# Skip products of the first tile on ScalarE, and the reciprocal rms spread ahead of residual and weights' copy

### What does this kernel compute?

```python
xn = rmsnorm(x, EPS_OUT)                      # x * rsqrt(mean(x*x) + eps)
zxbcdt = xn @ w_in                            # z, xbc, dt
xc = silu(conv4(xbc) + conv_b)                # xh (512 wide, 8 heads of 64), B, C
y = y_diag + y_off + d_skip[:, None] * xh     # chunked scan; the last term is the skip product
g = rmsnorm(y * silu(z), EPS_GATE) * norm_w
h = x + g @ w_out                             # x here is the residual
a = h + square(relu(rmsnorm(h) @ w_fc)) @ w_proj
x1 = layernorm(x + a)
f = silu((x1 @ w1.T) * s1) * ((x1 @ w2.T) * s2)
f = gelu((f @ h1.T) * sh1)
f = gelu((f @ h2.T) * sh2)
out = layernorm(x1 + (f @ w3.T) * s3)
```

### Which lines change?

Two things change. In tile 0, the skip products of chunks 2 and 3 are taken from GpSimd and formed by ScalarE, one activation with a scale per head, eight per chunk; a new semaphore tells VectorE. The counts of the old semaphore shift by two. On SyncE, in tiles 1 to 6, the transposed input's load and the spread of the reciprocal rms come first; then SyncE waits until the spread has landed, and issues the residual's load and the copy of the weights behind it.

```diff
@@ SyncE
                 def tile(i, at, at_x, at_xT, at_out, piece, half, next_half):
-                    load_residual(i, at)
                     if at_xT is not None:
                         load_xT(i + 1, at_xT)
                         spread_rstd(i + 1)
+                        sp.wait_ge(s_rsl, 16 * i + 16)
+                    load_residual(i, at)
                     copy_piece(piece)
                     load_half(2 * i + 1, half)
@@ ScalarE
                 def rows(w, i, c):
                     b = item(w, f"xt{c}")
-                    ge(act, s_skip, CH * i + c - 1)
+                    if w is w_first:
+                        ge(act, s_skip, c - 1)
+                    else:
+                        ge(act, s_skip, CH * i + c - 3)
                     nc.scalar.activation(xt[:, c % 2, :], b[:], ACT.Copy).then_inc(s_ad, 1)
+
+                def first_skip(w, c):
+
+                    act.wait_ge(s_ad, w.act(f"xt{c}") + 1 + ACT_BANKS)
+                    act.wait_ge(s_di, w.dve(f"yT{c - 2}") + 1)
+                    for n in range(HEADS):
+                        hs = slice(n * HDIM, (n + 1) * HDIM)
+                        ins = nc.scalar.activation(y[:, c % 2, hs], xt[:, c % 2, hs], ACT.Copy, scale=dskip_b[:, n:n + 1])
+                    ins.then_inc(s_skip0, 1)
...
                         softplus(step, w)
+                    if not mlp:
+                        first_skip(w, 2)
                     decays(w, i, 3)
...
                     gate_rms(step, w, i, 1)
+                    if not mlp:
+                        first_skip(w, 3)
                     if more:
                         xbc(w, i + 1, 3)
@@ GpSimd
-                    make_skip(w, i, 2)
+                    if mlp:
+                        make_skip(w, i, 2)
                     if mlp:
                         m_lo_part(i - 1, 4)
-                    make_skip(w, i, 3)
+                    if mlp:
+                        make_skip(w, i, 3)
@@ VectorE
                 def y_diag(step, w, i, c):
...
-                    dve.wait_ge(s_skip, CH * i + c + 1)
+                    if w is w_first and c >= 2:
+                        dve.wait_ge(s_skip0, c - 1)
+                    else:
+                        dve.wait_ge(s_skip, CH * i + c + 1 - (0 if w is w_first else 2))
```

### What did one profiled run look like?

The page is one execution under the profiler, slowest core; times in us unless marked ns, Lnnn a source line. Parts: engine busy times, 40 slices in busy tenths (PEclk is TensorE's granted clock), DMA queues, the critical chain, the costliest instruction groups (busy, mean ns, idle before and its releaser), DMA issues.

```text
span 1236.5 us, 19222 instructions
## 1 busy us (share of the span) xinstructions
PE 1206.6 (98%) x6524; PEld 1014.8 (82%) x6524; DVE 775.1 (63%) x1356; ACT 646.5 (52%) x1213; POOL 232.5 (19%) x210
## 2 busy tenths in 40 slices
PE   8899999999999999999999999999999999999996
PEld 6678888888888878788888888888888888888886
DVE  6898888889898888855525326345363362543623
ACT  6788888878787878756224124142141231422420
POOL 0526153534434261610000000000000000000000
PEclk9999999999999999999999999999999999999999
DMA  8112121212213131134400101001001010010000
GB/s 298 63 64 91 65 90 58 75 61 79 91 57 112 57 89 64 65 126 170 192 1 1 34 1 34 0 0 34 0 0 34 0 34 0 0 34 0 18 1 18
DMA packets 31128, 68.37 MB, mean 55 GB/s; under 512 B 3952, under 2 KB 22512, under 8 KB 29168
## 3 DMA queue, kind: packets, MB, share of 16 engines
q1 hardware_dynamic: 31088, 67.84, 15.8%
HBM read 59.43 MB, written 22.03 MB: 66 GB/s over the span
## 4 chain that ended last, share of the span: by engine, by line
issue 53%; POOL 0%; DVE 0%; POOLq 0%; DVEq 0%
POOL rsv_b L1863 0%; DVE o_sb L1933 0%; POOLq L1861 0%; DVEq L1704 0%; POOL rsv L235 0%; POOLq L440 0%
## 5 line engine op out<-in xcount | busy, mean ns | idle before, releaser
L1849 ACT ACTIVATE full<-bank,scale 128x512 f32<-128x512 f32 x128 | 88.3, 690 | 383.9 <-PE bank L1754 383.9
L1754 PE MATMUL bank<-hB_lo,h_sb 128*128 128x512 f32 x512 | 200.2, 391 | 0.0
L1754 PE MATMUL bank<-hB_hi,h_sb 128*128 128x512 f32 x512 | 199.6, 390 | 0.0
L1754 PE MATMUL bank<-hA_hi,h_sb 128*128 128x512 f32 x512 | 199.3, 389 | 0.0
L1754 PE MATMUL bank<-hA_lo,h_sb 128*128 128x512 f32 x512 | 199.2, 389 | 0.0
L1909 DVE CAST hA_hi<-full 128x512 fp32r<-128x512 f32 x64 | 27.3, 427 | 185.7 <-ACT full L1849 185.7
L1863 POOL TENSOR_TENSOR rsv_b<-mv_b,eps 128x4 f32<-128x4 f32 x8 | 10.7, 1343 | 624.3 <-DVE mv_b L187 624.3
L1754 PEld LDWEIGHTS bank<-hA_hi,h_sb 128*128 128x128 f32 x512 | 96.1, 188 | 20.1
L1754 PEld LDWEIGHTS bank<-hA_lo,h_sb 128*128 128x128 f32 x512 | 96.1, 188 | 20.1
L1754 PEld LDWEIGHTS bank<-hB_hi,h_sb 128*128 128x128 f32 x512 | 96.3, 188 | 19.2
L1754 PEld LDWEIGHTS bank<-hB_lo,h_sb 128*128 128x128 f32 x512 | 96.2, 188 | 19.1
(11 more groups left out here) (227 smaller groups left out, 2990.5 us busy)
## 6 DMA issues: line engine op xcount, KB each, us to landing
chk_xh<-w_ffn SPq DMA_DIRECT2D x16, 704.0 KB, 4.1
ffn_raw<-w_ffn SPq DMA_DIRECT2D x8, 1408.0 KB, 7.6
h_sb<-ffn_raw SPq DMA_DIRECT2D x2, 4096.0 KB, 19.0
xT<-x_t SPq DMA_DIRECT2D x8, 512.0 KB, 4.6
x_res<-x SPq DMA_DIRECT2D x8, 512.0 KB, 3.8
x_rows<-x SPq DMA_DIRECT2D x8, 512.0 KB, 3.3
x_in<-x_rows SPq DMA_DIRECT2D x8, 512.0 KB, 4.5
x_in<-x SPq DMA_DIRECT2D x7, 512.0 KB, 4.6
```

What stands on the lines that cost most here:

```text
L1754: ins = pe.matmul(o, a_, b_, start=first and n == 0, stop=last and n == 1, skip_group_check=True)
L1849: nc.scalar.activation(full[:, n % FULL, :], b[:], ACT.Gelu, scale=scale[:, 1 + n // KH, n % KH:n % KH + 1]).then_inc(s_gd, 1)
```

### How fast was the old version?

| | |
|---|---|
| median of three runs | 1238.65 us |
| profiled execution's own time / its span | 1238.24 us / 1236.5 us |
| PE busy (share of the span) | 1206.6 us (98%) |
| DVE busy | 775.1 us (63%) |
| ACT busy | 646.5 us (52%) |
| POOL busy | 232.5 us (19%) |

### What happened to the run time?

The kernel needs nearly the same time, 0.48% less.

The change takes 1233.67 us (median of seven runs, 1230.34 to 1234.56) where the kernel before took 1238.65 us (1235.75 to 1243.4). The ratio is 0.9952, with a 95% interval from 0.9937 to 0.9968: by the medians the kernel is 5.0 us faster. The profiled execution took 1233.7 us.

A forecast was written before the change was run, and what follows sets the result against it. TensorE was taken to set the pace in tiles 1 to 6, held up by VectorE idling for the spread; 1238.65 - 6.2 (idle time removed) + 0.9 (ScalarE in tile 0) = 1233.4 us, range 1229.0 to 1238.0.

The forecast's parts named there:

- the two waits of TensorE's weight loads for VectorE: Weight loads wait 5.7 us for the bank the diagonal sum frees, 4.1 us for the transposed output's low part.
- 6.2 of the 7.4 us: Tiles 1 to 6: of VectorE's 7.4 us idle for the spread reciprocal rms, 6.2 us should come off TensorE.
- The shorter hop: SyncE, tiles 1 to 6: short row's store to broadcast shortens by 1.8 us, more than VectorE's 1.23 us idle per tile.
- the residual, issued later, would still land in time: SyncE: the residual's load, issued later than before, was estimated to land in time for the sum that reads it.
- the residual's and the transposed input's loads ahead of the store together: SyncE, tile 2: with both loads queued just ahead, the broadcast follows the store by 3.23 us; without them 1.42 us (tile 0).
- The cost in tile 0: ScalarE's sixteen products of 128x64, 0.26 us each, 4.2 us in all; 0.9 us charged to the path.
- The hoped-for help from a GpSimd that no longer works beside VectorE: Tile 0: VectorE freed from GpSimd, with other gaps, should take up most of the remaining 2.8 us of ScalarE's work.

### Why was the prediction right?

The main cause, outright: in the kernel before, VectorE sat idle for 7.4 us in tiles 1 to 6 until the spread reciprocal rms had landed, and TensorE waited for VectorE behind it. SyncE's new order brings the spread in time. VectorE's idle time falls to nothing, the two waits of TensorE's weight loads for VectorE that the prediction named fall from 9.8 to 4.2 us, and those six tiles take 399.78 us in place of 405.53 us. With SyncE's order alone the kernel took 1233.3 us (ratio 0.9941, interval 0.9927 to 0.9954); with the skip products alone 1241.25 us (1.0007, interval 0.9997 to 1.0018).

**The size of the gain.** The prediction counted 6.2 of the 7.4 us off TensorE's path. The trace of the six tiles shows 5.75 us. Over eight kernels with idle times of 8.7, 7.4, 5.1, 2.1, 1.7 and (three) 0 us, those tiles took 406.88, 405.53, 403.19, 400.64, 400.89 and 399.78 to 400.11 us: the time follows the idle time, but the last 2 us of it are worth at most about 1 us. The traces show where the rest goes. VectorE's multiplication by the spread row took 1.23 us a tile as long as it waited, and 1.46 us (1.71 us in tile 1) where it starts at once, beside the end of a product on GpSimd. Idle time and multiplication together fell from 14.75 to 9.01 us, by 5.74 us, and in the other six kernels their sum moved as the time of the six tiles did, within 0.7 us. So nearly all of VectorE's wait was on the path, and a part of it came back as a slower multiplication. The prediction gave no reason why 1.2 of the 7.4 us should be lost; that its figure came close is luck.

**The shorter hop.** The prediction said that the distance from the short row's store to the broadcast (the hop) would fall by 1.8 us. It fell from a median of 3.3 to 1.42 us. The store completes only when the load issued just ahead of it has landed. In tile 2 of the kernel before, SyncE's queue around the store (172.04 us) and the broadcast (175.27 us) held

```profile
169.78 0.40 SPq L463 DMA_DIRECT2D x_res<-x  x1
170.45 0.39 SPq L450 DMA_DIRECT2D xT<-x_t  x1
...
175.86 0.59 SPq L470 DMA_DIRECT2D ffn_raw<-w_ffn  x1
```

The transposed input's load landed 4.6 us after its issue, at 175.05 us, and the broadcast, which waits for the store, went 0.2 us later. In the five kernels with a load just ahead of the store, the broadcast went 0.1 to 0.3 us after that load's landing in 22 of 30 tiles; in the other eight, all of them tiles 1 and 5, it went 0.4 to 1.2 us after it, which no run explains. The Trainium skill, in "DMA: Bandwidth & Descriptors", section "Queues, rings and completion order", says that descriptors are consumed in ring order on each DMA engine and that the increment which signals completion lands only after every earlier write from that engine; the trace agrees, with the 0.2 us between that landing and the broadcast. The prediction's estimate that the residual, issued later, would still land in time held as well: in tile 2 it is issued 5.9 us behind the store in place of 2.3 us ahead of it, and no engine waits for it.

**Which load was to blame.** Here the prediction was too coarse: it put the residual's and the transposed input's loads ahead of the store together as the cause, and the new order moves both. Moving either away was enough for most of the hop. With the residual back ahead of the store and the transposed input alone moved forward, the hop was a median of 1.7 us (3.5 us in tile 1), VectorE had no wait, and the kernel took 1232.92 us. With the transposed input just ahead, the residual and the weights' copy right behind the broadcast and no wait between, the hop was 1.7 us too; but the broadcast took 5.4 us and VectorE still idled 5.1 us. Two loads of 512 KB one after the other are what reached past the store; one alone lands at about the time at which the store would be done in any case, 1.42 us after its issue.

**The step that the prediction left out.** It argued from the hop alone. The broadcast itself also lands sooner when the weights' copy of 1,408 KB is not issued 0.6 us behind it. With the order as before and only that copy held back until the spread had landed, the hop stayed at 3.1 us, the broadcast took 3.6 us in place of 4.3 us, VectorE idled 2.1 us, and the kernel took 1233.33 us (ratio 0.9942, interval 0.9921 to 0.9963). The gain therefore had two sufficient routes: a hop shorter by 1.9 us, or a broadcast shorter by 0.7 us with its worst case down from 5.3 to 3.9 us. Both remove most of an idle time of 1.23 us a tile, and the change takes both. What counts is the sum, from the store's issue to the broadcast's landing. By estimate VectorE is ready about 6.5 us after the store, for in the kernel after its multiplication starts 6.5 us behind the store in five of the six tiles (6.9 us in tile 1) without waiting for the spread. The sum was 7.8 us on average before and is 5.4 us with the change; it was 6.9 us on either route alone, and there VectorE idled only 0.3 to 0.4 us a tile. For that reason the change's wait for the landing buys little: without it the hop stayed at 1.42 us, the broadcast took 5.4 us, VectorE idled 1.7 us, and the kernel took 1232.94 us.

**The cost in tile 0.** The prediction charged 0.9 us for sixteen products of 128x64 on ScalarE, estimated at 4.2 us of work. They took 4.0 us, 0.25 us each. The stretch from the store in tile 0 to the decays of tile 1 took 53.13 and 53.19 us with them, and 52.40 us on average (52.16 to 52.76) in six kernels without: 0.76 us. VectorE's waits in the kernel after, 54 to 98 us, name the place:

```profile
DVE E L1422 <- ACT GB L938: 1.7, 1, 1.7
```

ScalarE is late with the copy of a chunk's scores, and VectorE waits 1.7 us for it; the kernel before has no such row in tile 0. The hoped-for help from a GpSimd that no longer works beside VectorE is there, for in this stretch VectorE is busy 47.45 us in place of 49.41 us, but it does not outweigh the new waits. The timed ratio of this part alone, 1.0007, includes 1.

**What stays open.** The timed gains are larger than the traces' stretches explain, 6.8 us against 2.3 us for the kernel with the transposed input late and the residual behind, and the interval (4.5 to 9.3 us) does not hold the smaller number. Parts of the span that the change does not touch differ between executions: 43.3 to 46.5 us from the start to the store in tile 0, and a stretch at a lower clock in tile 7, which is told below. The two longest starts belong to the two kernels with skip products on ScalarE (46.28 and 46.49 us), but the largest part of the difference, a first wait of VectorE for ScalarE's exponentials of about 5 us in place of 3 us, stands in two kernels without them too. The kernel before, too, took 1238.65, 1239.92 and 1241.47 us on three occasions, and its one trace comes from the first. How often such parts occur in the timed runs is not known, so the split among the variants rests on the traces, and the total on the timed runs.

### What carries over to other kernels?

A small transfer that an engine waits for should not stand behind several large loads on the same queue: read the landing of the load ahead beside the issue that waits for the small transfer, and move early whatever can go early. A large copy that nobody waits for yet belongs behind the landing of the transfer that is waited for, which alone recovered nearly all of the gain here. Count the whole way, from the first issue to the landing, against the time at which the engine is ready for the data: either part can be shortened. And when an engine shows 98% busy, look in the rows of waits for the idle time of the engine that frees its buffers; its own busy share may hide a part of what it lost, here about half.

### What did the runs show of the hardware that was not expected?

The kernel before lost 1.16 us in tile 7, in the section to the last sum, which the change does not touch. The view by stretch, in tile 7 of the kernel before:

```profile
520.00:527.00 7.00, 5.55 (x31) 3.51 (x29) 6.59 (x9) 4.31 (x8) 5.95 (x5) 1.00 0.07 11
527.00:531.00 4.00, 4.00 (x24) 4.00 (x23) 2.77 (x5) 2.16 (x5) 0.76 (x1) 0.57 0.42 161
```

and at the same place of the kernel after:

```profile
517.00:524.00 7.00, 5.55 (x31) 3.52 (x29) 6.59 (x9) 4.30 (x8) 5.96 (x5) 1.00 0.08 12
524.00:528.00 4.00, 4.00 (x30) 3.48 (x29) 3.44 (x6) 2.71 (x7) 0.74 (x1) 1.00 0.42 159
```

After 7 us in which TensorE was busy for 5.55 us, the granted clock of the next 4 us was 0.57 in one execution, most of it at the lower level of 1.2 GHz, and 1.00, all at 2.4 GHz, in the other, with the same instructions and the same busy time ahead. The trace of the skip products alone shows such a drop too (0.69 over 3.5 us), as does that of the new order without the wait (0.58 over 4 us), and their section took 58.1 us; in the other five traces it took 56.9 us. No part of the change goes with it, so about 1.2 us of a difference between two single traces of this kernel can come from it alone.

The other thing is what GpSimd does beside VectorE. In the eight traces VectorE's multiplication of 128x1024 took 1.22 to 1.23 us in the 25 tiles where no product of GpSimd ran beside it, 1.25 to 1.31 us where one overlapped it by about 0.2 us, 1.45 to 1.46 us at 0.4 us and 1.71 to 1.72 us at 0.6 us. In tile 2 of the kernel after, GpSimd's product ends at 181.32 us and the multiplication starts at 180.94 us. No run moved GpSimd alone, so that it is the cause is not shown beyond this agreement in 48 tiles.
